# Writing out the engine loops of a one-core block of routed experts and attention, and reading token slices in place

**Profile.** How to read it: one execution, slowest core, us unless ns; L and a number is a source line. 1 busy time by engine, 2 the same in 40 slices (tenths; PEclk the granted TensorE clock), 3 DMA queues, 4 the chain that set the end, 5 groups by cost and what they waited for, 6 DMA issues and landing times.

```text
span 372.1 us, 9450 instructions
## 1 busy us (share of the span) xinstructions
PE 336.7 (90%) x2589; PEld 251.8 (68%) x2589; DVE 311.3 (84%) x1367; ACT 230.9 (62%) x685; POOL 140.4 (38%) x254
## 2 busy tenths in 40 slices
PE   5897999999698999999999999999999999999961
PEld 4834555556467777777877778776777777777851
DVE  2697787887788999899899999999999899999740
ACT  2333321214456787877778787787877778786841
POOL 0020211203641434547264463734447364463222
PEclk9999999999859999999999999999999999999986
DMA  6914000000000000000000000000000000000000
GB/s 175 244 46 116 0 0 0 0 0 3 0 1 2 2 9 3 8 0 7 0 7 7 0 7 0 7 7 0 7 0 7 0 7 7 0 7 0 9 7 7
DMA packets 12657, 6.59 MB, mean 18 GB/s; under 512 B 3508, under 2 KB 12236, under 8 KB 12644
## 3 DMA queue, kind: packets, MB, share of 16 engines
q1 hardware_dynamic: 12644, 6.43, 6.6%
HBM read 5.36 MB, written 1.06 MB: 17 GB/s over the span
## 4 chain that ended last, share of the span: by engine, by line
DVE 40%; PE 38%; issue 14%; ACT 3%; DMA 2%; DVEq 2%; POOL 1%; SPq 1%; POOLq 0%; ACTq 0%
PE bk L432 11%; DVE ssb L1081 8%; PE bq L481 5%; DVE k L1150 4%; PE bk L443 3%; DVE ss L1143 3%; PE bq L363 3%; DVE qh L1181 3%; PE bk L341 3%; DVE pTl L1109 3%; DVE nm L1093 3%; PE bk L344 2%; PE bk L456 2%; DMA rows<-in_p_rows 2%; DVE gs L966 1%
## 5 line engine op out<-in xcount | busy, mean ns | idle before, releaser
L1352 POOL TENSOR_TENSOR biasm<-bias,maskb 128x512 f32<-128x512 f32 x64 | 80.1, 1270 | 7.8 <-DVE mx L1081 7.6
L718 ACT ACTIVATE pr<-ssb,nm 128x128 f32<-128x128 f32 x256 | 81.4, 393 | 0.0
L432 PEld LDWEIGHTS bk<-kT,qT 64*128 64x128 f32 x512 | 63.4, 194 | 19.5 <-DVE mx L1081 9.9
L432 PE MATMUL bk<-kT,qT 64*128 64x128 f32 x512 | 75.5, 292 | 0.5 <-ACT kT L772 0.4
L1081 DVE CUSTOM_DVE_ANT_0 ssb<-bk,biasm 128x128 f32<-128x128 f32 x256 | 59.0, 286 | 9.6 <-issue 6.0
L1109 DVE TENSOR_TENSOR pTl<-bk,pTh 128x512 f16<-128x512 f32 x64 | 43.8, 684 | 0.9 <-ACT pTh L725 0.7
L725 ACT ACTIVATE pTh<-bk 128x512 f16<-128x512 f32 x64 | 38.0, 593 | 8.6 <-PE bk L443 8.6
L443 PE MATMUL bk<-const,pr 128*128 128x128 f32 x256 | 40.3, 280 | 0.3 <-ACT pr L718 0.3
L443 PEld LDWEIGHTS bk<-const,pr 128*128 128x128 f32 x256 | 28.4, 141 | 13.0 <-issue 5.3
L672 ACT ACTIVATE gs<-bk 128x512 f32<-128x512 f32 x20 | 11.9, 595 | 37.6 <-PE bk L341 36.6
L467 PE MATMUL bq<-wq,xnb 128*128 128x512 f32 x64 | 35.2, 636 | 0.0
(11 more groups left out here) (220 smaller groups left out, 703.8 us busy)
## 6 DMA issues: line engine op xcount, KB each, us to landing
xa<-in_x SPq DMA_DIRECT2D x4, 256.0 KB, 4.9
biasr<-relbias_scratch SPq DMA_DIRECT2D x4, 256.0 KB, 4.2
out<-ores SPq DMA_DIRECT2D x16, 64.0 KB, 1.6
wq<-in_L_cond_Wq SPq DMA_DIRECT2D x1, 512.0 KB, 3.9
wo<-in_L_cond_Wout SPq DMA_DIRECT2D x1, 512.0 KB, 4.8
rows<-in_p_rows SPq DMA_DIRECT2D x1, 304.0 KB, 6.5
wg<-in_L_cond_w_gate SPq DMA_DIRECT2D x1, 256.0 KB
wu<-in_L_cond_w_up SPq DMA_DIRECT2D x1, 256.0 KB
```

The costliest lines, as they stand in the source:

```text
L432: last = mm(SB[g % 2][:, i * T:(i + 1) * T], qT[half, HG * (g // 2) + i, :], kT[half, :], start=True, stop=True)
L718: last = fn(pr[:, g % 2, i, :], ssb[:, g % 2, i, :], ACT.Exp, bias=nm[:, HG * g + i:HG * g + i + 1])
L1352: g_.tensor_tensor(biasm[:, hs, :], bias[:, hs, :], maskb[:, bass.ds(m, 1), :].to_broadcast([128, HG, T]), ALU.add).then_inc(g_bias, 1)
```

**Starting point.**

- time, median of 3 runs (lowest to highest): 374.28 us (373.16 to 375.97)
- the profiled execution: its span: 372.1 us
- TensorE busy (weight loads, which overlap it): 336.7 us, 90% (251.8 us)
- VectorE busy: 311.3 us, 84%
- ScalarE busy: 230.9 us, 62%
- GpSimd busy: 140.4 us, 38%
- chain that ended last: VectorE 40%, TensorE 38%, "issue" 14%, ScalarE 3%, DMA 2%
- instruction fetches by DMA: 13 packets, 0.16 MB

**Reference program.**

```python
def reference(x, cond_64, mask, ...):
    x = x + moe(x, cond_64, ...)        # y = sum of 2 of 8 experts + shared expert
    x = x + attention(x, mask, ...)     # below
    return x

# attention
xn = ln(x, g_norm)
q = (xn @ Wq).reshape(b, n, 16, 64).transpose(0, 2, 1, 3)
k, v = split(xn @ Wkv)                  # one head of 64 each
k, v = concat(null_k, k), concat(null_v, v)
q, k = l2norm(q) * q_scale, l2norm(k) * k_scale
sim = einsum('bhid,bjd->bhij', q, k) * 8 + attn_bias
attn = softmax(where(masked, -big, sim))
out = einsum('bhij,bjd->bhid', attn, v)
return ln(out.reshape(b, n, 1024) @ Wout, g_out)
```

**Modification.** The loops of all engines are written out: every address is a fixed slice and every wait has a constant. The calls of `settle` and its semaphore are gone. GpSimd's copy `xnb` is gone too: TensorE reads the slice of `xT`, and waits for the group of `xT` instead of for the copy. The first lines below stand for all places of their kind.

```diff
-        xnb = sb("xnb", [128, T])
-        settled = sem("settled")
-        g_xn, g_bias, g_v, g_o = (sem(n) for n in ("g_xn", "g_bias", "g_v", "g_o"))
+        g_bias, g_v, g_o = (sem(n) for n in ("g_bias", "g_v", "g_o"))
-        def settle(engine):
-            engine.sem_inc(settled, 1)
...
-            with sp.Fori(0, B) as m:
+            for m in range(B):
                 store(m)
...
-                x_q = xT[:, bass.ds(q * GT, GT)]
+                x_q = xT[:, q * GT:(q + 1) * GT]
...
-                settle(pe)
-                mm(CB[:], esel[:, c, :], cT[:, bass.ds(q * GT, GT)], start=True, stop=True).then_inc(m_cb, 1)
+                mm(CB[:], esel[:, c, :], cT[:, q * GT:(q + 1) * GT], start=True, stop=True).then_inc(m_cb, 1)
...
-            with pe.Fori(1, NG) as q:
+            for q in range(1, NG):
...
                 if half == 0:
-                    pe.wait_ge(g_xn, m + 1)
-                mm(bq[:, half, :], xnb[:], wq[:, half * 512:(half + 1) * 512], start=True, stop=True).then_inc(t_q, 1)
+                    pe.wait_ge(one["a_xnT"], m // GB + 1)
+                mm(bq[:, half, :], xT[:, m * T:(m + 1) * T], wq[:, half * 512:(half + 1) * 512], start=True, stop=True).then_inc(t_q, 1)
...
-                mm(MB[:, 0:NH + 2 * D], xnb[:], wkvn[:], start=True, stop=True).then_inc(t_kv, 1)
+                mm(MB[:, 0:NH + 2 * D], xT[:, m * T:(m + 1) * T], wkvn[:], start=True, stop=True).then_inc(t_kv, 1)
...
-            with pe.Fori(2, B - 1) as n:
+            for n in range(2, B - 1):
                 step(n)
...
             # VectorE, biased_scores(m, g)
                 if later(m) or g >= 2:
                     dve.wait_ge(c_exp, 4 * m + g - 1)
-                settle(dve)
                 for i in range(HG):
...
             # VectorE, the attention steps
-            step(0)
-            step(1)
-            with dve.Fori(2, B - 1) as n:
+            for n in range(B + 1):
                 step(n)
-            step(B - 1)
-            step(B)
...
             # GpSimd
-            def tokens(m):
-                if not live(m):
-                    return
-                if later(m):
-                    pool.wait_ge(t_kv, m)
-                settle(pool)
-                g_.tensor_copy(xnb[:], xT[:, bass.ds(m * T, T)]).then_inc(g_xn, 1)
...
-                settle(pool)
-                g_.tensor_tensor(biasm[:, hs, :], bias[:, hs, :], maskb[:, bass.ds(m, 1), :].to_broadcast([128, HG, T]),
+                g_.tensor_tensor(biasm[:, hs, :], bias[:, hs, :], maskb[:, m:m + 1, :].to_broadcast([128, HG, T]),
                                  ALU.add).then_inc(g_bias, 1)
...
             def step(n):
                 p, x = n - 1, n + 1
-                tokens(x)
                 masked_bias(n, 3)
...
-            with pool.Fori(2, B - 1) as n:
+            for n in range(2, B - 1):
                 step(n)
```

More of the change, by code:

```diff
@@ L199, in build @@
                              "e_st", "e_var", "e_no", "e_mr"))
-        settled = sem("settled")
-        g_xn, g_bias, g_v, g_o = (sem(n) for n in ("g_xn", "g_bias", "g_v", "g_o"))
+        g_bias, g_v, g_o = (sem(n) for n in ("g_bias", "g_v", "g_o"))
         block = ctx.enter_context(nc.Block())
-        def settle(engine):
-            engine.sem_inc(settled, 1)
         def live(m):
-            return not isinstance(m, int) or 0 <= m < B
+            return 0 <= m < B
         def later(m):
-            return not isinstance(m, int) or m > 0
+            return m > 0
         def projected(m):
-            return bk[0] if isinstance(m, int) and m == B - 1 else bk[5]
+            return bk[0] if m == B - 1 else bk[5]
         @block.sync
@@ L269, in store @@
                 sp.wait_ge(g_o, 2 * m + 2)
-                sp.dma_start(out[bass.ds(m, 1)].rearrange("o t h -> (o t) h"), ores[:]).then_inc(d_out, 16)
-            with sp.Fori(0, B) as m:
+                sp.dma_start(out[m:m + 1].rearrange("o t h -> (o t) h"), ores[:]).then_inc(d_out, 16)
+            for m in range(B):
                 store(m)
@@ L280, in filled @@
         def filled(q, c):
-            return c + 2 if isinstance(q, int) and q == 0 and c in (2, 3) else MC * q + c + 1
+            return c + 2 if q == 0 and c in (2, 3) else MC * q + c + 1
         @block.tensor
@@ L331, in gate_up @@
             def gate_up(q, c):
-                x_q = xT[:, bass.ds(q * GT, GT)]
-                first = isinstance(q, int) and q == 0
+                x_q = xT[:, q * GT:(q + 1) * GT]
+                first = q == 0
                 if c in (2, 3):
@@ L346, in coefficients @@
             def coefficients(q, c):
-                if c > 0 or not isinstance(q, int) or q > 0:
+                if c > 0 or q > 0:
                     pe.wait_ge(m_h, EC * q + c)
-                settle(pe)
-                mm(CB[:], esel[:, c, :], cT[:, bass.ds(q * GT, GT)], start=True, stop=True).then_inc(m_cb, 1)
+                mm(CB[:], esel[:, c, :], cT[:, q * GT:(q + 1) * GT], start=True, stop=True).then_inc(m_cb, 1)
             def down(q, c):
@@ L358, in down @@
                 if c == 0:
-                    if not isinstance(q, int) or q > 0:
+                    if q > 0:
                         pe.wait_ge(m_x1, q)
@@ L669, in gate @@
                 act.wait_ge(m_gate, filled(q, c))
-                if not isinstance(q, int):
+                if q > 0:
                     act.wait_ge(m_hu, MC * q - MC + c + 1)
@@ L699, in token_deviation @@
                 rsqrt_seed(rstd[:, 2, :], rstd[:, 1, :], rstd[:, 0, :], m_sd, 2 * r)
-            with act.Fori(1, NG) as q:
+            for q in range(1, NG):
                 for c in range(MC):
@@ L841, in _ @@
             normalised_T(NG - 1, XB)
-            step(0)
-            step(1)
-            with act.Fori(2, B - 1) as n:
+            for n in range(B + 1):
                 step(n)
-            step(B - 1)
-            step(B)
         @block.vector
@@ L960, in later_group @@
             def later_group(q):
-                return not isinstance(q, int) or q > 0
+                return q > 0
             def leaky(q, c):
@@ L985, in groups_tokens @@
             def groups_tokens(r):
-                return xa[:, bass.ds(r * GB, GB), :], xc[:, bass.ds(r * GB, GB), :]
+                return xa[:, r * GB:(r + 1) * GB, :], xc[:, r * GB:(r + 1) * GB, :]
             def residual(r):
@@ L1051, in _ @@
             v.reciprocal(fro[:, 5:6], fro[:, 4:5]).then_inc(one["v_fror"], 1)
-            with dve.Fori(1, NG) as q:
+            for q in range(1, NG):
                 for c in range(MC):
@@ L1324, in squares @@
                 pool.wait_ge(m_st, 3 * r + 3)
-                xc_r = xc[:, bass.ds(r * GB, GB), :]
-                settle(pool)
+                xc_r = xc[:, r * GB:(r + 1) * GB, :]
                 g_.tensor_tensor(sq[:], xc_r, xc_r, ALU.mult).then_inc(m_sq, 1)
-            with pool.Fori(0, NG - 1) as r:
+            for r in range(NG - 1):
                 squares(r)
                 pool.wait_ge(m_nt, 3 * r + 3)
-                xc_r = xc[:, bass.ds(r * GB, GB), :]
-                settle(pool)
+                xc_r = xc[:, r * GB:(r + 1) * GB, :]
                 g_.tensor_tensor(xc_r, xc_r, rstd[:, 3, :].rearrange("p (b o) -> p b o", o=1).to_broadcast([128, GB, H]),
                                  ALU.mult).then_inc(m_xn, 1)
-            def tokens(m):
-                if not live(m):
-                    return
-                if later(m):
-                    pool.wait_ge(t_kv, m)
-                settle(pool)
-                g_.tensor_copy(xnb[:], xT[:, bass.ds(m * T, T)]).then_inc(g_xn, 1)
             def masked_bias(m, g):
@@ L1393, in output @@
                     pool.wait_ge(d_out, 16 * m)
-                settle(pool)
-                g_.tensor_tensor(ores[:], osc[:], xa[:, bass.ds(m, 1), :].rearrange("p o h -> p (o h)"),
+                g_.tensor_tensor(ores[:], osc[:], xa[:, m:m + 1, :].rearrange("p o h -> p (o h)"),
                                  ALU.add).then_inc(g_o, 1)
@@ L1408, in _ @@
             pool.wait_ge(one["a_xnT"], 1)
-            tokens(0)
             squares(NG - 1)
```

**Outcome.** The edit cost 0.63% of the run time.

| | before | after |
|---|---|---|
| median of 20 runs each (lowest to highest) | 374.98 us (373.08 to 377.63) | 377.93 us (374.65 to 379.58) |
| ratio after / before, 95% interval | | 1.0063 (1.004 to 1.0085) |
| span of the profiled execution | 372.1 us | 377.8 us |
| granted TensorE clock, mean of the span | 0.973 | 0.958 |
| TensorE / VectorE busy | 336.7 / 311.3 us | 341.1 / 320.3 us |

The kernel became slower by 0.6%, about 2.4 us (3.0 by the medians).

What follows compares the result with a forecast made beforehand. The loop over 16 batches decides, its steps a chain through VectorE, then TensorE; the saving is capped by TensorE's gap of about 0.65 us. Sum: 374.3 - 13 x 0.5 - 0.8 for start and end = 367.0 us, range 360 to 373.5.

Steps and rivals of the forecast that it cites:

- The forecast gain: Attention steps: VectorE's counter increments and register work for waits go, shortening TensorE's gap by 0.4 to 0.65 us a step.
- the already written-out step of batch 1: Window 115.94 to 131.74 us: took 15.80 us, 0.22 us less than a looped step, though with the increments kept.
- The term for GpSimd's earlier start: Attention steps: without the copy the first mask addition starts 0.29 us sooner, which may save or cost some tenths.
- its way to the other side: Each step: one more small instruction waits out a 1.24 us mask addition, or code arrives late; 381 us; over 1% slower: 0.09.
- Late fetch of straight-line code: Written-out loops: code fetched too late, an alternative within the 381 us case; no chance of its own, over 1% slower: 0.09.
- TensorE reading slices in place: Rival from the experiments, not the prediction: TensorE's reading of token slices in place costs time; no chance given.

**Why the prediction was wrong.**

**The main cause.** The change lets GpSimd start one mask addition of 128x512 elements 0.94 us earlier in each attention step. There it overlaps a VectorE subtraction of 128x4 elements (`pnd`) whose two inputs both lie in the on-chip memory, and neither in TensorE's accumulation memory, and the subtraction lasts until the addition is done: 1.19 us in place of 0.15. Holding that addition until the subtraction is written, in the changed kernel, took the step from 16.19 to 15.68 us and the kernel from 377.93 to 365.73 us, 2.2% below the kernel before. (Half of that, 6.8 of the 13.8 us between the two profiled spans, lies in these steps, 3.4 us in the tail, and 3.6 us ahead of them, 1.7 us of these before the attention steps, where the two kernels are the same.) A useless copy on GpSimd ahead of the addition did the same to the step.

**The forecast gain.** The prediction put the saving at 0.4 to 0.65 us a step, from waits computed in registers and from counter increments, and no more than TensorE's gap before the scaled queries. The mechanism was right and the size too large: with the new collision taken away, by the held addition, by the copy put back or by an unread copy, the step is 0.34 us shorter than before (15.68 against 16.02). Of these, 0.28 us are TensorE's idle time (0.75 to 0.47 us). Over the 14 intervals between the queries of batches 1 and 15 it is 4.5 us (224.1 to 219.6). The prediction also leaned on the already written-out step of batch 1, which took 0.22 us less than a looped one. That step isn't like the others: its fourth mask addition starts at 113.87 us, ahead of its scaled queries at 115.20, and GpSimd is busy for 4.22 us of it in place of 7.98. The changed kernel makes this plain: there the same step takes 15.68 us, only 0.11 us less than before, and 0.51 us less than the later ones, in which the collision stands.

**The step that failed.** The term for GpSimd's earlier start failed. The prediction said that it "may save or cost some tenths", counted only the copy's 0.29 us of it, and put nothing for it into the sum. A small instruction that waits out a whole addition in every step was only its way to the other side, at 1.0 us a step and 381 us, with 9% for slower by over 1%. That mechanism came true: it cost 0.51 us a step. The timeline of the kernel before had what was needed to place it. The addition began 7.04 us into the step, `pnd` ended 6.20 us into it, and ahead of the addition stood the copy of 0.29 us and pauses of 0.20, 0.21 and 0.35 us between GpSimd's small operations, here in its timeline of the kernel before:

```profile
263.11 0.19 POOL L1381 TENSOR_SCALAR onw<-onw 128x1 f32<-128x1 f32 x1 [0.20 <-POOL onw L1378]
...
263.79 0.27 POOL L1388 TENSOR_SCALAR nmr<-omv,onw 128x1 f32<-128x1 f32 x1 [0.21 <-POOL onw L1385]
...
265.44 0.45 POOL L1395 TENSOR_TENSOR ores<-osc,xa 128x128 f32<-128x128 f32 x1 [0.35 <-POOL osc L1390]
```

That is 1.05 us in all, more than the margin of 0.84, and the addition came 0.94 us sooner (each of these pauses is 0.08 to 0.10 us after the change). The 1.04 us of `pnd` weren't lost whole: against the kernel with the held addition VectorE's idle time in the step is 0.74 us in place of 0.96, and a later `nm` waits 0.12 us less. TensorE's gap before the scaled queries is 0.46 us in both, so it hid nothing. The step lost 0.51 us: 0.34 us ate the gain and 0.17 us made it slower than before. Over 14 intervals (224.1 us before, 226.4 after) the net is 2.3 us, the size of the measured difference.

**The tail.** The prediction said nothing of it. In the profiled executions the stretch from the last batch's queries to the end is 32.8 us before and 35.8 after. The last attention step's collision leaves TensorE a gap of 1.19 us (0.32 us in the other steps), and the granted clock falls earlier, 11.2 us into that stretch in place of 19.7. Windows of the kernel before, then of the one after, for the same two stretches of time:

```profile
350.00:355.00 5.00, 4.47 (x53) 3.93 (x50) 3.37 (x21) 3.36 (x13) 0.21 (x1) 1.00 0.01 3
355.00:360.00 5.00, 2.50 (x33) 2.11 (x34) 2.49 (x10) 2.98 (x9) 1.95 (x7) 0.90 0.05 13
```

```profile
350.00:355.00 5.00, 3.96 (x33) 3.61 (x34) 4.55 (x30) 3.84 (x12) 0.55 (x2) 0.82 0.00 0
355.00:360.00 5.00, 4.56 (x48) 4.12 (x46) 2.21 (x11) 2.59 (x9) 0.21 (x1) 0.84 0.00 2
```

That the collision brings the early fall is likely, and not shown beyond the profiled executions. With the copy put back, `pnd` collides in the last attention step alone, and the clock falls 9.3 us into the tail of 37.2 us. One more unread copy in that step took the collision away, the fall came at 17.4 us and the tail was 32.7 us. In all six profiled executions without a collision there the fall comes 17.4 to 20.0 us into the tail. But the clock differs from one execution to the next of the same kernel: the changed one took 374.65 us at a mean of 0.978 and 379.58 us, the longest of its 20 and the profiled one, at 0.958. So the 5.7 us between the two profiled spans (0.4 ahead of batch 1, 2.3 in the steps, 3.0 in the tail) overstate the difference. At nearly the same mean clock the two kernels differ by about 2 us, the steps' part: 372.75 to 373.34 us before (four executions at 0.973) and 375.05 us after (one at 0.974).

**The other rivals.** Late fetch of straight-line code, named in the prediction: fetches rose from 13 to 41 packets, and the written-out kernel with the addition held is the faster one, so they cost less than the loops did. TensorE reading slices in place: with nearly the same delay on GpSimd the step is 15.68 us whether it reads the copy or the slice. What the loops, the increments and the constant waits gave each, of the 0.34 us, wasn't taken apart.

**What to carry to other kernels.**

When a change shortens an engine off the critical path, write down when its long operations will start, relative to the steps of the engine that can be made to wait for them (here GpSimd's mask additions and VectorE), and look for that engine's small operations with two inputs in the on-chip memory in that interval. Such a collision stands in the profile as a long duration, not as a wait: an operation of 128x4 elements with a mean of 400 to 440 ns (`nm` in both kernels, `pnd` after the change) where single ones take 150 is the sign. The cure can be a wait: tie the long operation to the end of the small one, so that its place doesn't hang on a margin of tenths, and do it for the last, irregular step too, where it leaves a longer gap on TensorE (1.19 us here, 0.32 in the others).

**What the runs showed of the hardware.**

- VectorE operations with two inputs in the on-chip memory last to the end of the GpSimd operation that they meet, within 0.1 us, in the changed kernel's step: `pnd` to 268.36 (addition to 268.33), `nm` to 272.96 (271.67 + 3.73/3 = 272.91), `k` to 275.49 (275.40). Between two back-to-back additions one waiting operation gets through, and the next small one with it: `an` starts at 272.89 and lasts 0.15 us. This holds for the fused multiply-and-reduce `k` too, 0.22 to 0.23 us without mask additions and 1.01 us beside one.
- Not held up: an operation with one of its two inputs in the accumulation memory, and one with a single input. `pTl` (273.29, 0.67 us) and the reduction `ss` (273.89, 0.67 us) run beside the additions of 271.67 to 275.40 at full speed. The Trainium skill, page "SBUF — State Buffer", section "Who interferes with whom", states both: a VectorE operation with two inputs in SBUF, the on-chip memory, contends with a GpSimd one that reads SBUF, over a pair of ports that one of them holds alone, while a VectorE operation with at most one SBUF input, outside the modes that use both port pairs, doesn't contend. The traces agree with both halves: 1.19 us in place of 0.15 for `pnd`, and `pTl` and `ss` take 0.67 us beside an addition and 0.67 to 0.69 us in the kernel without mask additions.
- With the copy put back, the granted clock fell from 1.00 to 0.50 behind a TensorE gap of 1.16 us late in the kernel (342.7 us). With the unread copy a gap of 0.28 us at the same place left it at 1.00 until 351.3 us, behind a gap of 1.75 us. The last stretch was 37.2 us in the one and 32.7 us in the other. Single gaps of up to 0.75 us in the steady steps never moved it, in any of the eight profiled executions.
